# Context quantising and the x + bo split placed in the K projections instead of the last head pairs

**Profiler page.** One profiled execution on the slowest core, in us unless ns is written; L12 is line 12 of the kernel. 1 busy time (PEld: TensorE's weight loads), 2 busy tenths in 40 slices (PEclk: granted clock), 3 DMA queues, 4 the chain that ended last, 5 costly groups with the idle time before them and its releaser, 6 DMA issues.

```text
span 560.2 us, 10002 instructions
## 1 busy us (share of the span) xinstructions
PE 530.3 (95%) x3244; PEld 462.6 (83%) x3246; DVE 350.6 (63%) x695; ACT 355.9 (64%) x749; POOL 282.0 (50%) x237
## 2 busy tenths in 40 slices
PE   6999999899999999999999999999988888879887
PEld 5888888788888989999999999999967767767477
DVE  6222222495444677666666666666788888886755
ACT  3666666566666676767677777777655556556640
POOL 3444444545444454646464656555555545655340
PEclk9999999999999999999999999999999999999999
DMA  5333333223333212112111224414311111120002
GB/s 174 96 94 102 102 94 94 72 98 95 94 98 106 65 50 57 57 58 56 56 56 56 55 55 133 131 51 151 117 42 39 45 50 39 48 66 20 1 1 77
DMA packets 22775, 41.33 MB, mean 74 GB/s; under 512 B 3552, under 2 KB 3552, under 8 KB 22496
## 3 DMA queue, kind: packets, MB, share of 16 engines
q1 hardware_dynamic: 22752, 41.04, 25.2%
HBM read 39.98 MB, written 1.05 MB: 73 GB/s over the span
## 4 chain that ended last, share of the span: by engine, by line
PE 55%; DVE 19%; issue 10%; POOL 8%; ACT 6%; DMA 1%; POOLq 0%; SPq 0%; ACTq 0%; DVEq 0%
POOL acc_k L918 7%; PE acc L473 5%; PE acc L474 5%; PE acc L476 5%; PE p_v L545 4%; PE p_v L547 4%; PE p_v L546 4%; ACT probs L749 4%; PE acc L564 4%; PE acc L565 4%; PE acc L566 3%; PE p_t L531 3%; DVE nbias L1134 3%; DVE nmax L1132 2%; DVE ctx_f L1191 2%
## 5 line engine op out<-in xcount | busy, mean ns | idle before, releaser
L1082 DVE TENSOR_TENSOR w_lo<-raw,w_hi 128x512 fp32r<-128x512 f32 x64 | 44.2, 691 | 96.8 <-ACT w_hi L683 96.7
L749 ACT ACTIVATE probs<-p_s,nbias,rq_t 128x256 f32<-128x256 f32 x128 | 71.2, 561 | 51.6 <-DVE nbias L1134 51.6
L473 PE MATMUL acc<-xnt_hi,w_hi 128*128 128x512 f32 x256 | 100.3, 392 | 0.7 <-ACT xnt_hi L707 0.7
L474 PE MATMUL acc<-xnt_hi,w_lo 128*128 128x512 f32 x256 | 99.7, 390 | 0.0
L476 PE MATMUL acc<-xnt_lo,w_hi 128*128 128x512 f32 x252 | 98.2, 389 | 0.0
L936 POOL TENSOR_TENSOR wo_lo<-raw,wo_hi 128x512 fp32r<-128x512 f32 x31 | 40.1, 1293 | 100.2 <-ACT wo_hi L814 100.2
L683 ACT CAST w_hi<-raw 128x512 fp32r<-128x512 f32 x64 | 39.9, 623 | 67.8 <-PE acc L476 60.4
L545 PE MATMUL p_v<-w_hi,xnt_hi 128*128 128x256 f32 x256 | 77.3, 302 | 0.1
L547 PE MATMUL p_v<-w_hi,xnt_lo 128*128 128x256 f32 x256 | 72.4, 283 | 0.0
L546 PE MATMUL p_v<-w_lo,xnt_hi 128*128 128x256 f32 x256 | 72.3, 282 | 0.0
L918 POOL TENSOR_TENSOR acc_k<-acc_k,square 128x512 f32<-128x512 f32 x32 | 41.2, 1287 | 51.2 <-ACT square L698 51.2
(11 more groups left out here) (265 smaller groups left out, 1405.0 us busy)
## 6 DMA issues: line engine op xcount, KB each, us to landing
raw<-in_wv SPq DMA_DIRECT2D x36, 256.0 KB, 2.6
raw<-in_wk SPq DMA_DIRECT2D x32, 256.0 KB, 2.6
raw<-in_wq SPq DMA_DIRECT2D x32, 256.0 KB, 2.6
raw<-in_wo SPq DMA_DIRECT2D x31, 256.0 KB, 2.6
ctx_f<-in_ctx SPq DMA_DIRECT2D x2, 1024.0 KB, 6.0
xin<-in_x SPq DMA_DIRECT2D x4, 256.0 KB, 3.5
x_res<-in_x SPq DMA_DIRECT2D x4, 256.0 KB, 4.8
out_y<-xn SPq DMA_DIRECT2D x4, 256.0 KB, 2.1
```

What stands on the lines that cost most here:

```text
L473: pe.matmul(acc[n][:], hi[:, c, :], xnt_hi[:, c, :], start=(c == 0), stop=False)
L474: pe.matmul(acc[n][:], lo[:, c, :], xnt_hi[:, c, :], start=False, stop=False)
L749: act.activation(probs[:, b, a, :], p_s[:, a, :], ACT.Exp, bias=nbias[:, b, a:a + 1], scale=rq_t[:, 2 * b + a:2 * b + a + 1], accum_out=rs ...
```

**Old kernel.**

- time, median of three runs (lowest to highest): 561.58 us (561.24 to 564.05)
- the profiled execution's span: 560.2 us
- busy: TensorE, VectorE, ScalarE, GpSimd: 530.3, 350.6, 355.9, 282.0 us
- VectorE's busy tenths, 40 slices of 14 us: 6222222495444677666666666666788888886755
- TensorE's granted clock: 1.00 of full speed
- a 256 KB weight load, from issue to landing (median): 2.6 us
- the context's loads, 1024 KB each (median): 6.0 us
- x's second load, 256 KB each; bo, 256 KB (median): 4.8 us; 3.7 us

**Task.**

```
def fake_quant(x, scale, zp):
    q = jnp.clip(jnp.round(x / scale + zp), 0.0, 255.0)
    return (q - zp) * scale

def attn(h):            # h = layernorm(x)
    q, k, v = h @ Wq + bq, h @ Wk + bk, h @ Wv + bv
    q, k = rms_norm(q, gq), rms_norm(k, gk)      # over all 4096 columns
    p = softmax(q k^T / sqrt(128))               # per head
    return (p v) @ Wo + bo

x = x + attn(layernorm(x))
x = x + fake_quant(layernorm(x), s1, z1) @ fake_quant(ctx, s2, z2)
x = x + ffn(layernorm(x))
```

**Change tried.** The context is loaded in four parts of 512 KB during the K projections, and VectorE quantises each part, two tiles to an operation, with one pass after the weight split of each head from head 7 on. The result (1 MB of bf16) is stored to an HBM tensor, because the space that it lies in is wanted for Q, and loaded again in attention, between pairs 11 and 12. VectorE also makes the x + bo split, with one 128x512 pass after each of the next twelve weight splits; GpSimd and ScalarE have no part in it any more. TensorE adds the eight parts of x + bo in the last four K projections, as the first writes of the output banks, and the projections use the banks p_t and p_o instead of acc[0] and acc[1]. VectorE's and SyncE's loops over the K projections are written out. The passes in pairs 11 to 14 fall away.

```
         KS = T * 4
+        ctx_f = here("ctx_f", [P, B * NC, SKV], F32, q_at)
+        ctx_k = here("ctx_k", [P, B * NC, SKV], BF16, q_at + 8 * KS)
+        xb = here("xb", [P, NT, D], F32, q_at + 12 * KS)
+        xb_lo = here("xb_lo", [P, NT, D], F32R, q_at + 12 * KS)
+        xb_hi = here("xb_hi", [P, NT, D], F32R, q_at + 16 * KS)
+        bo_b = here("bo_b", [P, D], F32, q_at + 20 * KS)
+        ctx_kept = nc.dram_tensor("ctx_kept", (P, B * NC, SKV), BF16, kind="Internal").ap()
+
         x_res = here("x_res", [P, NT, D], F32, k_at)
-        xb_lo = here("xb_lo", [P, NT, D], F32R, k_at)
-        xb_hi = here("xb_hi", [P, NT, D], F32R, k_at + 22 * KS)
-        ctx_f = here("ctx_f", [P, B * NC, SKV], F32, k_at + 4 * KS)
-        bo_b = here("bo_b", [P, D], F32, k_at + 13 * KS)
...
@@ -316,8 +322,18 @@
                     sp.dma_start(raw[:, r, :], w[bass.ds(4 * i + r, 1)].rearrange("a p n -> (a p) n")
                                  ).then_inc(w_landed[r], 16)
 
-            with sp.Fori(1, NH // 4) as i:
+            sp.dma_start(qs_b[:], qscal.partition_broadcast(P)).then_inc(qs_landed, 16)
+            for i in range(1, NH // 4):
                 load_heads(wk, i, 0)
+                if i <= NT:
+                    g = slice(2 * (i - 1), 2 * i)
+                    sp.dma_start(ctx_f[:, g, :], ctx_t[:, g, :]).then_inc(ctx_landed[i - 1], 16)
+                if i == NT:
+                    sp.dma_start(bo_b[:], bo.partition_broadcast(P)).then_inc(x_bo_landed, 16)
+                    for t in range(NT):
+                        sp.dma_start(xb[:, t, :], x[t]).then_inc(x_bo_landed, 16)
+            sp.wait_ge(ctx_quantised, B * NC // 2)
+            sp.dma_start(ctx_kept, ctx_k[:]).then_inc(ctx_kept_out, 16)
             with sp.Fori(0, NH // 4) as i:
                 load_heads(wq, i, NH)
 
@@ -349,24 +365,20 @@
             with sp.Fori(1, 8) as p:
                 pair_loads(p)
 
-            sp.wait_ge(scores_ready, 2 * 13)
-            sp.dma_start(qs_b[:], qscal.partition_broadcast(P)).then_inc(qs_landed, 16)
-            half_ctx = B * NC // 2
-            sp.dma_start(ctx_f[:, 0:half_ctx, :], ctx_t[:, 0:half_ctx, :]).then_inc(ctx_landed, 16)
             pair_loads(8)
-            sp.dma_start(ctx_f[:, half_ctx:, :], ctx_t[:, half_ctx:, :]).then_inc(ctx_landed, 16)
             pair_loads(9)
             sp.wait_ge(scores_ready, 2 * 18)
-            sp.dma_start(bo_b[:], bo.partition_broadcast(P)).then_inc(x_bo_landed, 16)
-            for t in range(NT):
-                sp.dma_start(x_res[:, t, :], x[t]).then_inc(x_bo_landed, 16)
...
-            for p in range(11, NP - 1):
+            pair_loads(11)
+            sp.wait_ge(scores_ready, 2 * 22)
+            sp.wait_ge(ctx_kept_out, 16)
+            sp.dma_start(ctx_q[:], ctx_kept).then_inc(ctx_back, 16)
+            for p in range(12, NP - 1):
                 pair_loads(p)
             sp.dma_start(wo_last_f[:], wo[NH - 1]).then_inc(wo_last_landed, 16)
             pair_loads(NP - 1)
...
@@ -493,9 +505,16 @@
             pe.wait_ge(xt_hi, NT)
             for r in range(4):
                 project(0, r, 0)
-            with pe.Fori(1, NH // 4) as i:
+            with pe.Fori(1, NH // 4 - 1) as i:
                 for r in range(4):
                     project(i, r, 0)
+            for r in range(4):
+                pe.wait_ge(xb_lo_done, r + 1)
+                for part in (xb_hi, xb_lo):
+                    mm = pe.matmul(acc[r][:], ident_r[:], part[:, r, :], start=(part is xb_hi), stop=False,
+                                   skip_group_check=True)
+                mm.then_inc(xb_added, 1)
+                project(NH // 4 - 1, r, 0)
 
             project(0, 0, NH)
             project(0, 1, NH)
...
@@ -599,15 +618,8 @@
                             v_tile(p + 1, j, 1 - par, w_lo_dve, U1 + 4)
                         else:
                             v_tile(p + 1, j, 1 - par, w_lo_pool, 4 * p - 1)
-                    if last:
-
-                        for t in ((0, 1), (), (2,), (3,))[j]:
-                            pe.wait_ge(xb_lo_done, t + 1)
-                            for part in (xb_hi, xb_lo):
-                                pe.matmul(acc[t][:], ident_r[:], part[:, t, :], start=False, stop=False,
-                                          skip_group_check=True)
                     if not (first and j < 2):
-                        project_out(h - 1, b, first=(first and j >= 2), last=False)
+                        project_out(h - 1, b, last=False)
                     if j == 0:
                         pe.wait_ge(v_lo_done, 2 * p + 2)
                     probs_v(h, j // 2, b, par, own_bank=(last and j == 3))
...
@@ -720,6 +732,9 @@
                 if r < 2:
                     take(NH // 4 - 1, r + 2, 0, k_all, bk_c)
                 else:
+                    if r == 2:
+                        act.wait_ge(xb_added, NT)
+                        act.wait_ge(ctx_kept_out, 16)
                     take(0, r - 2, NH, q_all, bq_c)
             with act.Fori(1, NH // 4) as i:
                 for r in range(4):
@@ -814,10 +829,6 @@
                         act.copy(wo_hi[:], raw[:, 1, :]).then_inc(w_hi_done, 1)
                     else:
                         pair_weights_hi(0, par, j // 2, 3 + 2 * p + j // 2)
-                    if peeled(p, NP - 3, NP - 1) and b == 0:
-                        t = 2 * (p - (NP - 3)) + j // 2
-                        act.wait_ge(xb_done, t + 1)
-                        act.copy(xb_hi[:, t, :], x_res[:, t, :]).then_inc(xb_hi_done, 1)
 
             pair(0, 0)
             with act.Fori(0, (NP - 6) // 2) as i:
@@ -957,19 +968,6 @@
                     ins = pool.tensor_scalar(onehot[:, e, :], emf[:], float(e), None, ALU.is_equal)
                 ins.then_inc(experts_marked, 1)
 
-            def prepare(n):
-
-                if n == 0:
-                    pool.memset(ones_b[:], 1.0).then_inc(ones_b_made, 1)
-                if n < NT:
-                    pool.wait_ge(x_bo_landed, 16 * (NT + 1))
-                    pool.tensor_tensor(x_res[:, n, :], x_res[:, n, :], bo_b[:], ALU.add).then_inc(xb_done, 1)
-                else:
-                    t = n - NT
-                    pool.wait_ge(xb_hi_done, t + 1)
-                    pool.tensor_tensor(xb_lo[:, t, :], x_res[:, t, :], xb_hi[:, t, :], ALU.subtract
-                                       ).then_inc(xb_lo_done, 1)
-
             def split_low_rank():
 
                 pool.wait_ge(rab_hi_done, 1)
@@ -993,8 +991,8 @@
                         chunk_lo(wo_lo[:], wo_hi[:], 1, 4 + 4 * p + j)
                     else:
                         pair_chunk_lo(par, j // 2, 0, 4 + 4 * p + j)
-                    if peeled(p, NP - 5, NP - 1) and j % 2 == 0:
-                        prepare(2 * (p - (NP - 5)) + j // 2)
+                    if peeled(p, NP - 5, NP - 4) and j == 0:
+                        pool.memset(ones_b[:], 1.0).then_inc(ones_b_made, 1)
 
             pair(0, 0)
             with pool.Fori(0, (NP - 6) // 2) as i:
...
@@ -1099,9 +1097,59 @@
             dve.wait_ge(const_landed, 16 * 5)
             link(dve.scalar_tensor_tensor(out=g_c[:], in0=g_c[:], scalar=float(DH) ** -0.5, in1=gq_c[:],
                                           op0=ALU.mult, op1=ALU.mult))
-            with dve.Fori(1, NH // 4) as i:
+
+            def quant_constants():
+
+                dve.wait_ge(qs_landed, 16)
+                dve.reciprocal(qc[:, 0:1], qs_b[:, 0:1])
+                dve.reciprocal(qc[:, 1:2], qs_b[:, 2:3])
+                dve.tensor_tensor(qc[:, 2:3], qs_b[:, 0:1], qs_b[:, 2:3], ALU.mult)
+                dve.tensor_scalar(qc[:, 3:4], qs_b[:, 1:2], -1.0, MID, ALU.mult, ALU.add)
+                link(dve.tensor_scalar(qc[:, 4:5], qs_b[:, 3:4], -1.0, MID, ALU.mult, ALU.add))
+                link(dve.tensor_tensor(qc[:, 3:4], qc[:, 3:4], qc[:, 2:3], ALU.mult))
+                dve.tensor_tensor(qc[:, 5:6], qc[:, 4:5], qc[:, 2:3], ALU.mult)
+                link(dve.scalar_tensor_tensor(out=qc[:, 6:7], in0=qc[:, 4:5], scalar=float(D), in1=qc[:, 3:4],
+                                              op0=ALU.mult, op1=ALU.mult))
+
+            def quantise_ctx(g, step):
+
+                n = slice(2 * g, 2 * g + 2)
+                c = ctx_f[:, n, :]
+                if step == 0:
+                    dve.wait_ge(ctx_landed[g], 16)
+                    dve.tensor_scalar(c, c, qc[:, 1:2], qs_b[:, 3:4], ALU.mult, ALU.add).then_inc(ctx_step, 1)
+                elif step == 1:
+                    dve.wait_ge(ctx_step, 2 * g + 1)
+                    dve.tensor_scalar(c, c, QMIN, QMAX, ALU.max, ALU.min).then_inc(ctx_step, 1)
+                else:
+                    dve.wait_ge(ctx_step, 2 * g + 2)
+                    dve.tensor_scalar(ctx_k[:, n, :], c, ROUND, ROUND + MID, ALU.add, ALU.subtract
+                                      ).then_inc(ctx_quantised, 1)
+
+            def split_x(t, step):
+
+                if step == 0:
```

(94 more changed lines are left out.)

**Forecast.** TensorE was taken to set the pace in attention's loop, but the chain through VectorE's quantising passes in pairs 11 to 14. The sum 561.6 - 20.3 + 1.8 + 2.5 = 545.6 led to 545 us, range 538 to 553.

**After the run.** The kernel now needs 3.6% less time.

The changed kernel takes 541.41 us (median of four runs), the kernel before 562.31 us in the same comparison: a ratio of 0.9635 with a 95% interval of 0.9605 to 0.9665, 20.9 us faster. The profiled executions span 540.1 and 560.2 us.

The account below looks back on a forecast made before the run.

Parts of the forecast that it names:

- The gain: Attention, pairs 11 to 14: the last nine heads go from 105.0 us to 84.7 at the loop's pace, saving 20.3 us.
- The eight matmuls for x + bo: K projections, where TensorE is full: the added matmuls, at 0.22 us per 512 columns, cost 1.8 us.
- Stalls in the K projections: K projections: late landing of the last context part, and bo and x on the weights' queue, allowed 2.5 us together.
- The sum: Whole kernel: 561.6 us before, less 20.3 gained, plus 1.8 for matmuls and 2.5 for stalls, gives 545.6 us.

**Why the prediction was right, and which terms were off.**

**The cause.** VectorE's 24 quantising passes lay in the chain that leads from one softmax slot (the softmax of one 128x512 score tile, two a head) to the next in pairs 11 to 14, and TensorE waited for it there. With the context's part alone moved, and the x + bo work left on GpSimd and ScalarE where it was, the kernel took 539.57 us against 562.41: the nine heads from head 21 to head 30 went from 105.0 to 83.2 us. In the whole change they take 83.0 us, and TensorE's waits for pt_lo fell from 13.5 to 0.9 us in total. It was a chain more than a lack of VectorE's time: in the kernel before without the clipping, one of the three passes for a tile, VectorE had 9.4 us of work a head, which is the loop's pace, and a head still took 10.97 us. That kernel took 553.81 us: the eight passes gave 8.6 us back instead of nearly all of 20.

**The gain, forecast as 20.3 us.** The forecast was that the nine heads would come to the loop's pace. Right in place, a little small: they gained 21.9 us. The sum put all nine at 9.41 us, the mean of the 21 heads before them. Eight of them now take 9.38 us each, the loop's pace in full (from 12.0 to 12.2 us before); the ninth, in which no pass lay, is shorter: 8.03 us now, and it was 8.52 already before. Another 0.9 us came from the heads ahead of them, 0.7 of it at head 21, where eight small operations on the quantiser's constants had stood in VectorE's queue (head 20 to 21: 9.93 us before, 9.19 after).

**The eight matmuls for x + bo, forecast as +1.8 us.** Right: the K projections went from 84.3 to 86.1 us. Where the matmuls had stood, in pair 15, next to nothing was saved for it. With them gone the nine heads take 83.0 us and the stretch from the last o_lo to the end 50.7 us; with the context alone moved, and the matmuls still there, it is 83.2 and 50.9 us.

**Stalls in the K projections, forecast as 2.5 us.** The forecast was that the last part of the context would land late, and that bo and x behind it would hold up the weights. This term was wrong: the K projections grew by the 1.8 us of the matmuls and no more. The late landing was foreseen rightly, VectorE waited 1.3 us for the last part of the context, but TensorE ran 90 matmuls in 20 us all the same, and VectorE had time left in each head (busy 9.7 of 20 us). Nobody waited for x and bo. And the passes were short, 0.7 to 0.8 us for two tiles (1.03 for the late one), where 1.0 to 2.8 us had been allowed for.

**Why the same work was so much cheaper there.** Its passes took 33.5 us of VectorE before and 8.7 us after. In attention each of the 24 began inside an operation of GpSimd and ended 0.3 to 0.4 us after it. With x + bo alone moved away from GpSimd, the one pass that had run beside it fell from 1.40 to 0.43 us and the other two kept 1.51 and 1.28 us; the kernel took 556.77 us instead of 562.41. In the K projections the pass starts right after the weight split, ahead of GpSimd's sum of squares; only the one that had to wait for its load began inside that sum, and it took 1.03 us instead of 0.81. From the timeline of the kernel after, a usual pass and the late one:

```profile
36.02 0.69 DVE L1126 TENSOR_SCALAR ctx_k<-ctx_f 128x1024 bf16<-128x1024 f32 x1
36.62 1.29 POOL L929 TENSOR_TENSOR acc_k<-acc_k,square 128x512 f32<-128x512 f32 x1 [1.49 <-ACT square L710]
...
55.60 1.29 POOL L929 TENSOR_TENSOR acc_k<-acc_k,square 128x512 f32<-128x512 f32 x1 [1.43 <-ACT square L710]
56.41 1.03 DVE L1120 TENSOR_SCALAR ctx_f<-ctx_f,qc,qs_b 128x1024 f32<-128x1024 f32 x1 [1.33 <-DMA ctx_f<-in_ctx]
```

The Trainium skill (SBUF — State Buffer, Who interferes with whom) says that VectorE and GpSimd share a pair of ports as an exclusive lock: of a GpSimd operation and a VectorE tensor_scalar in a 2-port mode, or a VectorE operation with two SBUF inputs if the GpSimd operation reads SBUF, the one that starts second waits for the first to end, and a tensor_reduce never waits. The trace agrees for the passes, if they ran in such a mode, which no row names, and for nbias, a 128x2 operation with two SBUF inputs, which took 0.16 us or, begun inside a GpSimd operation, 1.12 us. nmax, a tensor_reduce, kept 0.68 us beside GpSimd, but it reads PSUM, so that it tests the rule less. From the timeline of the kernel before:

```profile
424.62 0.16 DVE L1134 TENSOR_TENSOR nbias<-nmax,rq_t 128x2 f32<-128x2 f32 x1
429.23 0.68 DVE L1132 TENSOR_REDUCE nmax<-p_s 128x2 f32<-128x512 f32 x1
429.94 1.12 DVE L1134 TENSOR_TENSOR nbias<-nmax,rq_t 128x2 f32<-128x2 f32 x1
...
429.75 1.29 POOL L946 TENSOR_TENSOR q_lo<-q_all,q_hi 128x512 fp32r<-128x512 f32 x1
```

**What the prediction did not have.** The first K copy came 1.1 us later, 16.3 instead of 15.2 us. About 0.2 us of it is x's landing; the rest is x's 16 transposes, at 421 ns each instead of 273. The exchange of output banks between the transposes and the projections does not bring this about by itself: made alone in the kernel before it left 273 ns. What does stays open; each kernel was traced once, so that it may be a difference between executions.

**The sum.** It gave 545.6 us, 4.2 more than was measured. The gain was 2.7 us larger than forecast (21.9, 0.9 and 0.2 us against 20.3) and the stalls 2.5 us smaller, while the 1.1 us at the start were not foreseen.

**The two halves do not add up.** The context's move alone gave 22.8 us, the x + bo move alone 5.6 us, both together 20.9 us. x + bo was in the way only as a neighbour of VectorE's passes. With these gone, its work on GpSimd and ScalarE cost next to nothing in the pairs (83.2 us for the nine heads with it, 83.0 without), and moving it cost 1.8 us of matmuls where TensorE is full: the kernel with the context alone moved is the faster one, at 539.57 us.

**What to carry to other kernels.**

Place an engine's side work where its operations stand in nobody's chain; that the engine has idle time in a stage is not enough. Here VectorE has idle time in both stages, and the context's passes cost 22.8 us in one and nothing in the other, where the K projections took 84.3 us with them as without. Price a short VectorE operation with the GpSimd operation that runs beside it, since it may have to wait for that one to end: here 0.43 us became 1.40. Test the halves of a change by themselves: here the context's half carried all of the gain, and the half with x + bo paid only as long as the context's passes were still in the pairs.

**What the runs showed of the hardware that was not expected.**

A pass over 128x1024 fp32 took 0.69 to 0.81 us on VectorE ahead of GpSimd's operation. A pass over half as much took 1.26 to 1.66 us when it began inside a GpSimd operation of 1.3 to 1.5 us, and the clipping pass 0.43 us without one.

x's transposes ran at 421 or 273 ns each at a granted clock of 1.00 (2.4 GHz) in the records of both kernels. The warm-up matmuls ahead of them, of the same size and on constants, took 421 to 422 ns in both: in the changed kernel the transposes still ran at the warm-up's pace, and the granted clock does not show the difference. Idle before them, TensorE had 0.81 us in the changed kernel and 0.85 us with x + bo alone moved, the two slow cases, and 0.62 us or less in the five others traced. Whether that, the moment at which x lands, or the single execution decides was not settled.
